# A two-layer graph network: expert outputs scaled and added in memory by scatters, in place of a combine pass

## The chip, the cores and the metric

The kernel runs on one core of a Trainium2 chip. The metric is device time in microseconds (us) of one launch. The programs of the five engines (TensorE = PE, VectorE = DVE, ScalarE = ACT, GpSimd = POOL, SyncE = SP) are written by hand, with semaphores between them.

## What is computed

Two layers act on 6250 node rows of 256 floats. Each adds to the rows a graph part over 100000 edges and a dense part; then a feed-forward part with experts is added. The change touches the end of layer 0 and the beginning of layer 1:

```python
# layer 0, feed-forward: 8 experts, each token goes to its best two
x = x + _L0_ffn_ref(_layernorm(x), gamma, beta, Wr, br, W1, b1, W2, b2)
#   routes  = top 2 of (xe @ Wr + br), shares = softmax over the two
#   output  = sum over the two of share * (gelu(xe @ W1[e] + b1[e]) @ W2[e] + b2[e])
xn = _layernorm(x)
x = x + _L1_gnn_ref(xn, edge_index, W, att_src, att_dst, bias) + _L1_mix_ref(xn, w_qkv, ...)
```

Layer 1's first stage multiplies the normalised rows with the graph weights, and, scaled by a function of their norm (an arctanh), with the weights of the mixer.

## The kernel before

The rows lie in 49 tiles of 128 (`T = 49`, 6272 rows with the padding), and stay in SBUF as `g.xn`, [128, 49, 256], from stage to stage. Stages are blocks that run one after the other: all engines meet at the end of each, and where `clear_semaphores` (L69 to L76) stands between two, SP sets the semaphores to zero while the others wait.

**layer0_routes** (L1018 to L1215). VectorE normalises a tile into `xe` (L1102, a ring of four), SP stores it to `xe_table` in memory (L1058), TensorE turns it (L1190) and multiplies it with the routing weights (L1196). The next tile but three waits for its store (L1101). Then VectorE picks two experts for each token, and finds for each (token, choice) a slot: experts are given blocks of 256 slots (`SLOTS`), 56 blocks in all (`BLOCKS`), since that is the most that any routing needs; slots that no token fills stay empty. `slot_token`, the token of each slot, is made by 14 rounds (`GROUPS`) over seven tiles each: VectorE builds two 0/1 matrices (L1167, L1169) and multiplies one with the token numbers (L1172), TensorE multiplies them (L1213, `r_slots`, 112 columns) and sums over all rounds. Two buffers each: round n waits for TensorE's round n-2 (L1165).

**layer0_experts** (L1218 to L1337). For each block POOL gathers 256 rows of `xe_table` by `slot_token`, in two indirect transfers of 128 rows (L1266), TensorE turns them (L1306), ScalarE copies, TensorE multiplies up (L1316), ScalarE applies gelu, TensorE multiplies down (L1327), VectorE adds the bias (L1295, `y`), SP stores 256 KB to `y_table` (L1254) and loads the weights of the block four ahead (L1248, L1249, a ring of four, 1154 KB a block). TensorE's order is written out: up(i), turn(i+1), down(i-1).

**layer0_combine** (L1340 to L1374). For each of the 49 tiles POOL gathers the two rows of each token from `y_table` (L1357); VectorE adds them to `g.xn`, each times its share (L1365, L1367), and takes mean and variance (L1369, L1371). TensorE has nothing to do here.

**layer1_projections** (L1377 to L1571). SP loads the weights (L1408 to L1412). VectorE makes the scale factors of all 49 tiles at once from mean and variance (L1459 to L1504: some 50 dependent instructions on [128, 49]), ScalarE gives two logarithms, then VectorE folds the attention vectors into the weights (L1508, L1510). After that comes a loop over tiles: VectorE writes `c_pair`, the row under two scalings (L1518, L1519, in `rows`), TensorE turns it (L1553), ScalarE copies, TensorE multiplies (L1564, L1568), VectorE takes the own scores (L1526 to L1534, tile t), ScalarE copies two results out (L1448 to L1453), VectorE takes statistics of them (L1537), SP stores them. VectorE's step is: `rows(t + 2)`, own scores of t, statistics of t. `over_tiles` (L137) writes five tiles out and puts 44 into a hardware loop of two tiles.

## Time and profile before

| | |
|---|---|
| median of 3 runs | 4693.44 us (4693.31 to 4706.97) |
| profiled execution: its time | 4692.84 us |
| its span | 4690.9 us |
| mean granted clock of TensorE | 0.842 of full |
| busy: PE, DVE, ACT, POOL | 3460.8, 2810.4, 1445.8, 2520.2 us |
| routes, from | 1654 us |
| experts, from | 1786 us |
| combine, from | 2216 us |
| projections of layer 1, from | 2349 us |
| last stage, from | 2585 us |

Times in the profile are us from the span's start. A busy time is the time in which an engine had an instruction in work; idle time counts only where the next stage waits for it. The share of busy time over the span mixes stages of different kinds, so each stage is to be read by itself. L12 is line 12 of the kernel before; in the changed kernel most lines have moved by a few.

### The profile page before, as it was taken

The page shows a single profiled execution, that of the slowest core. Times are in us where ns is not written, and L with a number is a line of the kernel's source. Part 1 is how long each engine was busy: PE and PEld are TensorE (multiplying, and loading weights), DVE is VectorE, ACT ScalarE, POOL GpSimd, SP SyncE. Part 2 cuts the span into 40 slices and gives each one's busy share as a digit, 9 for nine tenths or more (in the row PEclk, how much of TensorE's full clock was granted, in tenths as well). Part 3 has the DMA queues.
Part 4 walks back from the last instruction along what each step waited for, and adds up shares of the span by engine and source line. Part 5 has one row for each costly group of instructions (what it writes and reads, how often), then busy time and mean ns, then how long its engine had stood idle before and what let it go on. Part 6 is the DMA issues. An engine that isn't in the chain of part 4 may idle for free. (4 is left out here: it accounts for less than half of the span.)

```text
span 4690.9 us, 66816 instructions
## 1 busy us (share of the span) xinstructions
PE 3460.8 (74%) x18715; PEld 2871.3 (61%) x18715; DVE 2810.4 (60%) x7857; ACT 1445.8 (31%) x3675; POOL 2520.2 (54%) x2788
## 2 busy tenths in 40 slices
PE   0496778778777768998079277777777777777777
PEld 0275666666666667887079266666666666666665
DVE  5454566666666552001655477777777777777775
ACT  0152111111111132332033244444444444444443
POOL 0004777777777602222700566667666666666662
PEclk9998999899989959999589577778777787778777
DMA  3103333333333315665334322222222222222221
GB/s 122 28 31 93 102 100 101 101 101 100 101 102 101 83 56 181 233 233 181 100 103 126 95 80 78 76 69 80 78 74 80 75 76 71 79 73 80 77 73 22
DMA packets 271825, 447.14 MB, mean 95 GB/s; under 512 B 50545, under 2 KB 193356, under 8 KB 271628
## 3 DMA queue, kind: packets, MB, share of 16 engines
q0 software_dynamic: 94752, 264.28, 20.2%
q1 hardware_dynamic: 176987, 181.84, 12.1%
q8 instruction: 39, 0.64, 0.1%
q14 instruction: 47, 0.38, 0.0%
HBM read 386.02 MB, written 66.36 MB: 96 GB/s over the span
## 5 line engine op out<-in xcount | busy, mean ns | idle before, releaser
L1767 POOL DMA_INDIRECT e_messages<-att_table,e_sources x882 | 863.6, 979 | 309.9 <-issue 265.7
L785 POOL DMA_INDIRECT b_messages<-sup_table,b_sources x882 | 855.6, 970 | 287.0 <-issue 228.1
L948 PE MATMUL b_agg<-b_messages,b_spread 128*128 128x256 f32 x1764 | 480.6, 441 | 193.0 <-DMA b_messages<-sup_table,b_sources 193.0
L948 PEld LDWEIGHTS b_agg<-b_messages,b_spread 128*128 128x128 f32 x1764 | 392.9, 226 | 280.9 <-issue 189.4
L2208 PE MATMUL e_aggps<-e_messages,e_spread 128*128 128x260 f32 x1764 | 473.6, 435 | 10.9 <-DVE e_messages L2012 10.9
L2208 PEld LDWEIGHTS e_aggps<-e_messages,e_spread 128*128 128x128 f32 x1764 | 383.5, 221 | 109.3 <-issue 26.4
L1750 POOL TENSOR_SCALAR e_rootin<-e_norm 128x1 f32<-128x1 f32 x147 | 221.1, 1504 | 305.9 <-ACT e_squares L1869 143.2
L1266 POOL DMA_INDIRECT d_rows<-xe_table,slot_token x112 | 106.0, 946 | 410.1 <-PE d_turn L1306 260.3
L845 DVE TENSOR_SCALAR b_spread<-node,e_dst,e_weight 128x128 f32<-128x128 f32 x882 | 237.0, 357 | 103.5 <-PE b_agg L948 74.3
L2011 DVE TENSOR_TENSOR e_messages<-e_messages,e_ex 128x2304 f32<-128x2304 f32 x98 | 250.2, 2553 | 47.8 <-ACT e_ex L1838 47.8
L1295 DVE TENSOR_TENSOR d_y<-d_down,d_w 128x512 f32<-128x512 f32 x56 | 38.7, 691 | 388.2 <-PE d_down L1327 388.2
L825 ACT COPY b_gathered<-b_agg 128x256 f32<-128x256 f32 x49 | 18.3, 373 | 724.0 <-PE b_agg L948 724.0
L1753 POOL TENSOR_TENSOR e_r<-e_rootin,e_exponent 128x1 f32<-128x1 f32 x147 | 194.0, 1319 | 26.9 <-POOL e_rootin L1750 26.9
L994 PE MATMUL b_up<-b_h1t,b_w 128*128 128x128 f32 x1568 | 188.1, 278 | 22.6 <-ACT b_h1t L830 22.6
L1327 PE MATMUL d_down<-d_w,d_hidden 128*128 128x256 f32 x896 | 202.5, 379 | 0.0
L994 PEld LDWEIGHTS b_up<-b_h1t,b_w 128*128 128x128 f32 x1568 | 178.7, 192 | 34.2 <-ACT b_h1t L830 34.2
L955 PE MATMUL b_down<-b_w,b_hidden 128*128 128x256 f32 x784 | 177.5, 379 | 1.7 <-ACT b_hidden L834 1.2
L1327 PEld LDWEIGHTS d_down<-d_w,d_hidden 128*128 128x128 f32 x896 | 166.0, 190 | 20.3
L1869 ACT ACTIVATE e_squares<-e_mixed 128x512 f32<-128x512 f32 x49 | 31.0, 632 | 448.6 <-DVE e_mixed L2054 448.6
L2049 DVE RECIPROCAL e_divisor<-e_divisor 128x512 f32<-128x512 f32 x49 | 164.3, 3353 | 3.6
L955 PEld LDWEIGHTS b_down<-b_w,b_hidden 128*128 128x128 f32 x784 | 145.2, 190 | 20.0 <-ACT b_hidden L834 1.4
L834 ACT ACTIVATE b_hidden<-b_up,b_b 128x128 f32<-128x128 f32 x392 | 112.0, 368 | 136.5 <-PE b_up L994 136.5
(443 smaller groups left out, 7824.0 us busy)
## 6 DMA issues: line engine op xcount, KB each, us to landing
d_w<-L_ffn_down SPq DMA_DIRECT2D x56, 640.0 KB, 4.8
d_w<-L_ffn_up SPq DMA_DIRECT2D x56, 514.0 KB, 3.7
conv<-c_conv SPq DMA_DIRECT2D x49, 384.0 KB, 2.8
e_conv<-conv SPq DMA_DIRECT2D x49, 384.0 KB
y_table<-d_y SPq DMA_DIRECT2D x56, 256.0 KB, 2.1
b_messages<-sup_table,b_sources POOLq DMA_INDIRECT x882
e_messages<-att_table,e_sources POOLq DMA_INDIRECT x882
att_table<-c_table SPq DMA_DIRECT2D x49, 134.0 KB, 1.8
```

The lines of the kernel that those rows point to most:

```text
L785: pool.indirect_dma_start(messages[:, b, j, :], None, g.sup_table[:, :], bass.IndirectOffsetOnAxis(ap=sources[:, b, j:j + 1], axis=0)).the ...
L845: last = dve.tensor_scalar(spread[:, half, j, :], g.node[:, :], g.e_dst[:, e], g.e_weight[:, e], ALU.is_equal, ALU.mult)
L948: last = pe.matmul(agg_ps[:, 0:D], spread[:, half, j % HALF, :], messages[:, b, j, :], start=j == 0, stop=j == STEPS - 1)
L955: last = pe.matmul(down_ps[:, 0:D], hidden[:, c, :], w_2[:, c, :], start=c == 0, stop=c == FF // P - 1)
L994: last = pe.matmul(up_ps[u][:, (o % 4) * P:(o % 4 + 1) * P], w_1[:, c, o * P:(o + 1) * P], h1_t[:, c, :], start=c == 0, stop=c == 1)
L1327: last = pe.matmul(down_ps[i % 2][:, r * D:(r + 1) * D], hidden[:, i % 2, c, r * P:(r + 1) * P], w_2[:, i % WB, c * D:(c + 1) * D], start= ...
L1750: pool.tensor_scalar(root_in[:, :], x, low, None, op).then_inc(s[bounded], 1)
L1753: last = pool.tensor_tensor(out, root_in[:, :], exponent[:, :], ALU.pow)
L1767: pool.indirect_dma_start(messages[:, b, j, :], None, g.att_table[:, :], bass.IndirectOffsetOnAxis(ap=sources[:, b, j:j + 1], axis=0)).the ...
L2011: dve.tensor_tensor(features, features, e.rearrange("p (j h) -> p j h", h=4).unsqueeze(3).broadcast_to([P, HALF, 4, 64]), ALU.mult)
L2049: dve.reciprocal(divisor[:, :, :], divisor[:, :, :])
L2208: last = pe.matmul(agg_ps[:, 0:D + 4], spread[:, j, :], messages[:, b, j, 0:D + 4], start=j == 0, stop=j == STEPS - 1)
```

## The change

- **Routes.** At the start SP stores all of `g.xn` (6272 KB) into a new table `x2_table`, with 256 more rows for empty slots. The products of a round become two: token numbers times the 0/1 matrix, now on POOL, and shares times the same matrix, on VectorE; TensorE sums both (224 columns). So each slot gets its token and its share. The shares are made ahead of the rounds. At the end VectorE makes `slot_row`: the token's row, or one of the 256 spare rows where the slot is empty.
- **Experts.** VectorE adds the bias into `y_plain`, then multiplies each half by the slots' shares into `y` (a ring of `YB = 5`). POOL adds `y` into `x2_table` by two accumulating scatters a block, `LAG = 3` blocks behind its gathers; each block's scatters wait until those of the block before have landed. SP's store is gone.
- **Combine.** Removed. Mean and variance are taken in the projections.
- **Projections.** SP first loads the rows back from `x2_table`, seven transfers of seven tiles, ahead of the weights. VectorE folds the weights first, takes the statistics of tiles 0 to 6, makes their scale factors (`norms(0)`, `scales(0)`), and starts the tiles. The statistics of the rest (`arrive`) stand three to a step in steps 0 to 4, then two; the scale factors of tiles 7 to 20 are made at the end of step 4 and in step 5, those of 21 to 48 at the end of step 18 and in step 19. All engines' loops over tiles are written out.

```diff
 layer0_routes
+            sp.dma_start(g.x2_table[0:NP, :].rearrange("(t p) n -> p t n", p=P), g.xn[:, :, :]).then_inc(s["x1_out"], 16)
             for t in range(T):
                 sp.wait_ge(s["xe_ready"], t + 1)
...
+            for n in range(GROUPS):
+                t0 = n * GROUP % T
+                pool.wait_ge(s["hits_ready"], n + 1)
+                pool.tensor_tensor(cols_of[:, n % 2, :, 0, :], hits[:, n % 2, :, :],
+                                   token[:, t0:t0 + GROUP].unsqueeze(2).broadcast_to([P, GROUP, SLOT_TILES]), ALU.mult).then_inc(s["tokens_ready"], 1)
...
-                dve.tensor_tensor(cols_of[:, n % 2, :, :], g.node[:, 0:SLOT_TILES].unsqueeze(1).broadcast_to([P, GROUP, SLOT_TILES]),
-                                  pos_hi[:, at].unsqueeze(2).broadcast_to([P, GROUP, SLOT_TILES]), ALU.is_equal)
+                dve.tensor_tensor(hits[:, n % 2, :, :], g.node[:, 0:SLOT_TILES].unsqueeze(1).broadcast_to([P, GROUP, SLOT_TILES]),
+                                  over_slots(pos_hi[:, at]), ALU.is_equal).then_inc(s["hits_ready"], 1)
                 dve.tensor_tensor(rows_of[:, n % 2, :, :], g.node[:, :].unsqueeze(1).broadcast_to([P, GROUP, P]),
                                   pos_lo[:, at].unsqueeze(2).broadcast_to([P, GROUP, P]), ALU.is_equal)
-                dve.drain()
-                dve.tensor_tensor(cols_of[:, n % 2, :, :], cols_of[:, n % 2, :, :],
-                                  token[:, t0:t0 + GROUP].unsqueeze(2).broadcast_to([P, GROUP, SLOT_TILES]), ALU.mult).then_inc(s["pairs_ready"], 1)
+                dve.wait_ge(s["hits_ready"], n + 1)
+                dve.tensor_tensor(cols_of[:, n % 2, :, 1, :], hits[:, n % 2, :, :], over_slots(share[:, at]), ALU.mult).then_inc(s["pairs_ready"], 1)
...
 layer0_experts
-                sp.dma_start(g.y_table[i * SLOTS:(i + 1) * SLOTS, :].rearrange("(r p) n -> p r n", p=P), y[:, i % 2, :, :]).then_inc(y_out[i % 2], 16)
...
+            def scatter(i):
+                pool.wait_ge(s["y_ready"], i + 1)
+                if i >= 1:
+                    pool.wait_ge(scattered, 16 * SUB * i)
+                for r in range(SUB):
+                    pool.indirect_dma_start(g.x2_table[:, :], bass.IndirectOffsetOnAxis(ap=g.slot_row[:, i * SUB + r:i * SUB + r + 1], axis=0),
+                                            y[:, i % YB, r, :], None, compute_op=ALU.add).then_inc(scattered, 16)
...
+                if i >= LAG:
+                    scatter(i - LAG)
+            for i in range(BLOCKS - LAG, BLOCKS):
+                scatter(i)
+            pool.wait_ge(scattered, 16 * SUB * BLOCKS)
...
+                dve.tensor_tensor(y_plain[:, i % 2, :, :], down_ps[i % 2][:, :].rearrange("p (r n) -> p r n", r=SUB),
+                                  w_2[:, i % WB, HC * D:HC * D + D].unsqueeze(1).broadcast_to([P, SUB, D]), ALU.add)
+                dve.drain()
+                if i >= YB:
+                    dve.wait_ge(scattered, 16 * SUB * (i - YB + 1))
+                for r in range(SUB):
+                    last = dve.tensor_scalar(y[:, i % YB, r, :], y_plain[:, i % 2, r, :], g.slot_share[:, i * SUB + r:i * SUB + r + 1], None, ALU.mult)
+                last.then_inc(s["y_ready"], 1)
...
-def layer0_combine(nc, g):
...
 layer1_projections
+        SHARES = [slice(0, 7), slice(7, 21), slice(21, T)]
...
+            for n in range(T // GROUP):
+                sp.dma_start(g.xn[:, n * GROUP:(n + 1) * GROUP, :],
+                             g.x2_table[n * GROUP * P:(n + 1) * GROUP * P, :].rearrange("(t p) n -> p t n", p=P)).then_inc(s["rows_in"], 16)
             sp.dma_start(w_att[:, :, 0:D], g.w["L1_gnn_W"].rearrange("(c p) n -> p c n", p=P)).then_inc(s["weights"], 16)
...
+            def arrive(t):
+                dve.wait_ge(s["rows_in"], 16 * (t // GROUP + 1))
+                dve.bn_stats(stats[:, t % 2, :], g.xn[:, t, :])
+                dve.drain()
+                dve.bn_aggr(mv[:, t, :], stats[:, t % 2, :])
+
             def rows(t, b):
+                for n in range(1, len(SHARES)):
+                    if t == SHARES[n].start:
+                        dve.drain()
+                        scales(n)
+                        dve.drain()
...
-            over_tiles(dve, step)
+            for t in range(T):
+                early = SHARES[0].stop + 3 * t if t < 5 else SHARES[1].stop + 1 + 2 * (t - 5)
+                for k in range(early, min(early + (3 if t < 5 else 2), T)):
+                    arrive(k)
+                step(t, t % 2)
+                for n in range(1, len(SHARES)):
+                    if t + 3 == SHARES[n].start:
+                        dve.drain()
+                        norms(n)
```

`norms(n)` and `scales(n)` are the instructions of L1459 to L1486 and of L1488 to L1504, over the tiles of one share.

The order of instructions on the engines, at three places. First POOL, in the kernel before, at the end of the experts and the start of the combine (`d_rows` are the gathered rows of the experts, `f_rows` those of the combine):

```order
L1266 DMA d_rows<-xe_table,slot_token 128x256 [waits d_turned_done]
L1266 DMA d_rows<-xe_table,slot_token 128x256
L1266 DMA d_rows<-xe_table,slot_token 128x256 [waits d_turned_done]
L1266 DMA d_rows<-xe_table,slot_token 128x256
L1220 UNCONDITIONAL_BRANCH
L1351 UNCONDITIONAL_BRANCH [waits barrier_Pool_Activation_PE_DVE_SP_gather]
L1357 DMA f_rows<-y_table,places 128x256 x8
L1357 DMA f_rows<-y_table,places 128x256 [waits f_added]
```

and in the changed kernel, from the start of the experts:

```order
L1281 UNCONDITIONAL_BRANCH [waits barrier_Pool_Activation_PE_DVE_SP_gather]
L1295 DMA d_rows<-xe_table,slot_token 128x256 x8
L1288 DMA x_table<-d_y,slot_row 6528x256 [waits d_y_ready]
L1288 DMA x_table<-d_y,slot_row 6528x256
L1295 DMA d_rows<-xe_table,slot_token 128x256 [waits d_turned_done]
L1295 DMA d_rows<-xe_table,slot_token 128x256
L1288 DMA x_table<-d_y,slot_row 6528x256 [waits rows_gathered4,d_y_ready]
L1288 DMA x_table<-d_y,slot_row 6528x256
```

Each pair of gathers is now followed by a pair of scatters, which waits for y and for the scatters before it.

Second SP, at the start of the projections, before:

```order
L72 UNCONDITIONAL_BRANCH
L1406 UNCONDITIONAL_BRANCH [waits barrier_Pool_Activation_PE_DVE_SP_release]
L1408 DMA c_watt<-L_gnn_W 128x2x256
L1409 DMA c_att<-L_gnn_att_src 128x256
L1410 DMA c_att<-L_gnn_att_dst 128x256
L1412 DMA c_wconv<-L_mix_w_qkv 128x2x768
L1416 DMA att_table<-c_table 128x268 [waits c_table_ready]
L1418 DMA conv<-c_conv 128x6x128 [waits c_conv_ready]
```

and now:

```order
L74 UNCONDITIONAL_BRANCH
L1409 UNCONDITIONAL_BRANCH [waits barrier_Pool_Activation_PE_DVE_SP_release]
L1412 DMA nodes<-x_table 128x7x256 x7
L1414 DMA c_watt<-L_gnn_W 128x2x256
L1415 DMA c_att<-L_gnn_att_src 128x256
L1416 DMA c_att<-L_gnn_att_dst 128x256
L1418 DMA c_wconv<-L_mix_w_qkv 128x2x768
L1422 DMA att_table<-c_table 128x268 [waits c_table_ready]
L1424 DMA conv<-c_conv 128x6x128 [waits c_conv_ready]
```

Seven loads of rows stand ahead of the four loads of weights.

Third DVE, one step of the projections' loop, before:

```order
L1518 TENSOR_SCALAR c_pair<-nodes,x_mean,c_rstd 128x256 [waits c_turned_done]
L1519 TENSOR_SCALAR c_pair<-nodes,x_mean,c_rstdlog 128x256
L1526 COPY c_own<-c_attps 128x8 [waits c_projected]
L1527 COPY a_dst<-c_attps 128x4
L1532 TENSOR_TENSOR c_table<-c_own 128x4 [waits c_table_out1]
L1534 SCALAR_TENSOR_TENSOR c_table<-c_table 128x4
L1537 BN_STATS conv_stats<-c_conv 128x6 [waits c_conv_ready]
L1537 BN_STATS conv_stats<-c_conv 128x6 x5
```

and now, the last one of the three `arrive` of a step and what follows:

```order
L1535 BN_STATS c_stats<-nodes 128x6 [waits c_rows_in]
L1537 BN_AGGR c_mv<-c_stats 128x2
L1549 TENSOR_SCALAR c_pair<-nodes,c_mv,c_rstd 128x256 [waits c_turned_done]
L1550 TENSOR_SCALAR c_pair<-nodes,c_mv,c_rstdlog 128x256
L1557 COPY c_own<-c_attps 128x8 [waits c_projected]
L1558 COPY a_dst<-c_attps 128x4
L1563 TENSOR_TENSOR c_table<-c_own 128x4 [waits c_table_out0]
L1565 SCALAR_TENSOR_TENSOR c_table<-c_table 128x4
L1568 BN_STATS conv_stats<-c_conv 128x6 [waits c_conv_ready]
L1568 BN_STATS conv_stats<-c_conv 128x6 x5
```

Two instructions for each arriving tile stand ahead of the pair.

## Rows read from the trace of the kernel before

**Rows 1.** Stages in windows: window, length, busy us of engines, PE clock, DMA share, GB/s
```profile
1800.00:2213.00 413.00, 410.97 (x2005) 361.18 (x2004) 38.59 (x56) 144.28 (x334) 96.44 (x102) 1.00 0.65 222
2368.00:2575.00 207.00, 199.90 (x1539) 188.52 (x1540) 117.51 (x566) 77.81 (x190) 0.00 (x0) 0.99 0.39 120
```

**Rows 2.** Timeline at both edges of the combine: start us, length us
```profile
2212.41 0.69 DVE L1295 TENSOR_TENSOR d_y<-d_down,d_w 128x512 f32<-128x512 f32 x1 [2.76 <-PE d_down L1327]
...
2341.73 0.43 DVE L1369 BATCH_NORM_STATS2 f_stats<-nodes 128x6 f32<-128x256 f32 x1
2342.23 0.18 DVE L1371 BATCH_NORM_AGGREGATE f_mv<-f_stats 128x2 f32<-128x6 f32 x1
...
2349.09 0.38 SPq L1408 DMA_DIRECT2D c_watt<-L_gnn_W  x1
```

**Rows 3.** DMA issues by line: count, KB each, median us to landing
```profile
nodes<-x SPq DMA_DIRECT2D x1, 6272.0 KB, 21.9
x_plus<-x SPq DMA_DIRECT2D x1, 6272.0 KB, 39.3
...
d_rows<-xe_table,slot_token POOLq DMA_INDIRECT x112, 3.3
f_rows<-y_table,places POOLq DMA_INDIRECT x98, 2.7
```

**Rows 4.** Timeline of the routes, first tiles
```profile
1655.65 0.47 SPq L1055 DMA_DIRECT2D r_br<-L_ffn_br  x1
...
1667.85 0.67 PE L1190 MATMUL r_turn<-ident,r_xe 128*128 128x128 f32 x2
```

**Rows 5.** Groups by line, 1740 to 1787 us: count, busy us, mean ns, idle before
```profile
L1213 PE MATMUL r_slots<-r_colsof,r_rowsof 128*128 128x112 f32 x196 | 28.0, 302 | 26.0 <-DVE r_colsof L1172 26.0
...
L1169 DVE TENSOR_TENSOR r_rowsof<-node,r_poslo 128x896 f32<-128x896 f32 x14 | 15.2, 1084 | 0.0
L1172 DVE TENSOR_TENSOR r_colsof<-r_colsof,r_token 128x784 f32<-128x784 f32 x14 | 13.7, 976 | 1.0
```

**Rows 6.** Timeline of the last stage, one stretch of DVE and POOL
```profile
3512.83 2.56 DVE L2011 TENSOR_TENSOR e_messages<-e_messages,e_ex 128x2304 f32<-128x2304 f32 x1 [0.53 <-ACT e_ex L1838]
3512.84 2.63 POOL L1750 TENSOR_SCALAR e_rootin<-e_norm 128x1 f32<-128x1 f32 x1 [2.31 <-ACT e_squares L1860]
```

**Rows 7.** Groups by line, POOL, whole span
```profile
L386 POOL COPY nodes<-a_xn 128x256 f32 x46 | 18.5, 402 | 177.9 <-DVE a_xn L423 177.9
L1750 POOL TENSOR_SCALAR e_rootin<-e_mv 128x1 f32<-128x1 f32 x49 | 16.7, 340 | 26.5 <-DVE e_mv L2075 23.1
```

**Rows 8.** Timeline of the experts, one block
```profile
2065.73 0.60 PE L1306 MATMUL d_turn<-ident,d_rows 128*128 128x128 f32 x4
...
2066.61 0.94 POOL L1266 DMA_INDIRECT d_rows<-xe_table,slot_token  x1 [5.15 <-PE d_turn L1306]
...
2067.86 0.94 POOL L1266 DMA_INDIRECT d_rows<-xe_table,slot_token  x1 [0.30 <-issue]
...
2069.83 0.69 DVE L1295 TENSOR_TENSOR d_y<-d_down,d_w 128x512 f32<-128x512 f32 x1 [6.66 <-PE d_down L1327]
```

**Rows 9.** Timeline, start of the projections, DVE
```profile
2349.42 0.25 DVE L91 TENSOR_SCALAR c_rstd<-c_var 128x49 int32<-128x49 int32 x1
...
2363.52 0.75 DVE L1508 TENSOR_TENSOR c_folded<-c_watt,c_att 128x256 f32<-128x256 f32 x2
...
2367.09 0.41 DVE L1518 TENSOR_SCALAR c_pair<-nodes,x_mean,c_rstd 128x256 f32<-128x256 f32 x1
```

**Rows 10.** Timeline, loop of the projections, DVE
```profile
2375.39 0.17 DVE L1526 COPY c_own<-c_attps 128x8 f32<-128x8 f32 x1 [5.60 <-PE c_conv L1568]
...
2379.40 0.17 DVE L1526 COPY c_own<-c_attps 128x8 f32<-128x8 f32 x1
...
2382.55 0.40 DVE L1518 TENSOR_SCALAR c_pair<-nodes,x_mean,c_rstd 128x256 f32<-128x256 f32 x1
...
2383.60 0.17 DVE L1526 COPY c_own<-c_attps 128x8 f32<-128x8 f32 x1 [0.33 <-PE c_conv L1568]
...
2578.93 0.17 DVE L1526 COPY c_own<-c_attps 128x8 f32<-128x8 f32 x1 [0.34 <-PE c_conv L1568]
```

## What I expect

> **What bounds the kernel now.** I read the stages in windows first, then the timeline at the edges of the stages that the change touches, then the groups by line and the landings of transfers inside them. In the experts TensorE is busy 410.97 of 413 us at full clock, 7.34 us a block for 56 blocks [rows 1]: the reader should see that nothing else matters there as long as it stays hidden. In layer 1's projections TensorE is busy 199.90 of 207 us, 4.08 us a tile [rows 1], but VectorE feeds it: its step is hardly shorter than TensorE's. Between the two lies the combine, in which TensorE does nothing. It runs from the last expert sum (2212.41) to the last statistics (2342.4), and the projections begin at 2349.09, some 6.5 us after, which is the clearing of semaphores between stages [rows 2]. All three and the routes ahead of them are in series, so each stage is summed by itself.
>
> **Part 1: the combine goes.** Before, from the start of the last y (2212.41) to the start of the projections (2349.09) it is 136.7 us [rows 2]. After, the last y costs its 0.69 us and two scalings of 0.4 us that overlap a little, 1.5 us. The scatter of block 54 becomes ready at 2210.5, two issues of 1.25 us apart [rows 8], and lands some 3.3 us after its second one, 2215; then block 55's two, the second begun at 2216.3, landed at 2219.5. With 6.3 us of clearing the projections begin at 2225.5 to 2226. **Gain 123.6 us.**
>
> **Part 2: experts.** Per block POOL issues two gathers and two scatters, 4 x 1.25 = 5.0 of 7.34 us [rows 8]. Where the scatter of j is queued ahead of the gather of j+4: y(j) is ready 1.5 us after the block boundary, the scatters take to 4.1, the gathers' second begins at 5.35 and lands at 8.7 by the 3.3 us of [rows 3]. TensorE turns it in the block after next, 7.34 + 3.9 = 11.2 us after that boundary (the turn lies 3.5 us ahead of the end of its block: 2065.73 against a y at 2069.83, [rows 8]). So 2.5 us are to spare. A block's scatters also wait for those of the block before: hidden while 1.25 us plus the landing stays below 7.34, so up to a landing of 6.1 us. No row shows an accumulating scatter. The nearest rows are the plain gathers, 2.7 us alone and 3.3 beside the weight loads [rows 3]; below that nothing can be faster, above it I let the landing go to twice, 6.6. I take 3.3 to 4.5, as it moves the same rows and only reads the target besides: **0 us**. The weight loads wait for y, 0.8 us later than before, with a block to spare; the store that SP no longer issues was hidden too.
>
> **Part 3: routes.** (a) The 6272 KB store of the rows is issued on SP ahead of the 49 small stores, at 1656.1. The two large copies of the start show that a queue serves one after the other: 21.9 us for the first (with 782 KB ahead), and the second 17.9 us behind it [rows 3]. So 20 us, between 17.9 and 21.9. VectorE's fifth xe waits for the first small store, now at about 1677; TensorE turned that tile at 1667.85 [rows 4]. **+10.** (b) The slot groups: 14 rounds of three VectorE instructions of 0.98, 1.08 and 0.97 us, 2.94 us a round; TensorE's 28.0 us lie beside them, and doubled columns make at most 4.0 us a round [rows 5]. New is a POOL product of 128x784 that reads SBUF while VectorE has instructions with two SBUF inputs. The trace shows what happens to such a pair: a one-element POOL operation, 0.34 us at other places [rows 7], takes 2.63 us when it begins beside a 2.56 us product of VectorE [rows 6]. It waited for the whole instruction. So I sum POOL's time in: each round the product waits for VectorE's second instruction, and VectorE's third waits for the product. The price of the product: a POOL copy of 256 columns takes 402 ns [rows 7], so 1.23 us for 784 with one input, and twice that as the upper end; between them 1.8. **14 x 1.8 = +25**, ends 17 and 34 (0 if VectorE isn't held up, see the rivals). (c) Shares ahead of the loop, eight small instructions at its end, TensorE's longer last round: 0.8 + 1.5 + 1.1 = **+3.4**.
>
> The Trainium skill, SBUF — State Buffer, section Who interferes with whom, makes this a rule in both directions: a VectorE instruction with two SBUF inputs and a GpSimd one that reads SBUF exclude each other for the whole instruction, whoever comes first. For the direction in which VectorE waits, I have only that page; if it failed, (b) would be about 5 us and not 25. The price by GPSIMD Engine Reference, section 3.1, is 4497 ns for a tensor_tensor of 2048 float32, from which I estimate 1.7 us for 784; with it (b) would be 24.
>
> **Part 4: start of the projections.** Before, from 2349.1 to the first pair it is 18.0 us: norms and scales 14.1 us (49 columns), folding the weights 3.6 us [rows 9]. After, seven row loads of 896 KB stand ahead of the four weight loads in SP's queue, and VectorE's first instruction is the folding. 6272 KB take 18 to 19.5 us [rows 3], the weights' 1280 KB another 5 to 7: folding begins at 25.6 instead of not waiting at all. Then 3.6 us folding, seven statistics of 0.62 us (0.50 from one instruction to the next, [rows 2], and 0.12 to the next tile) = 4.3, and 53 dependent instructions on 7 columns: 13.0 us, a tenth less than at 49 columns. The first pair comes at 46.8: **+28.8 us.**
>
> **Part 5: loop of the projections.** Before, 203.5 us from the first own score (2375.39) to the last (2578.93) [rows 10]. A VectorE step is 3.15 us from the own scores to the next pair (it waits for ScalarE in between), and 0.72 us for the pair [rows 10]: 3.87 against TensorE's 4.08. There is no room for what is put in. Steps 1 to 4 carry three statistics: 5.73 us each, 22.9. The second norms and scales are 13.2, and reach step 5 with two statistics: 18.3. Steps 6 to 18: twelve of 5.11 and one of 4.49, 65.8. The third norms and scales, 13.7, reach step 19: 17.6. TensorE meanwhile has one tile of work and stands; it turns and projects the next in 4.6 us, and I allow 2 more for a lower clock after the stop. Then 27 tiles at 4.1 us, written out and so without the loop's jumps (110.4), and the last, which has no turn, 3.6. With 1.7 us for TensorE's slow tile after the first stop it is 247 us: **+43.4 us.**
>
> **Sum:** -123.6 + 0 + 10 + 25 + 3.4 + 28.8 + 43.4 = -13 us. The profiled execution took 4692.84 us (span 4690.9), the median of the runs is 4693.44; 0.3%, which is what a measurement can tell from no change, is 14 us. Forecast **4680**.
>
> **Rivals.**
> A. VectorE isn't held up by POOL's product. For it: POOL's copy lies beside VectorE in the first projections with nobody slower, but there VectorE reads one SBUF operand. Against it: [rows 6]. Then 25 becomes 5: 4680 - 20 = **4660**.
> B. The scatters bind the experts. Each block waits for the scatter before, on POOL, and behind the waiting scatter stand the next gathers, for which TensorE waits. Price 56 x (1.25 + landing - 7.34). It gives back the gain from a landing of 6.3 us on; at twice the gather's, 6.6, it is +28.6: **4709**, and +107 more than the forecast at 8 us (4787). For it: add in memory needs a read of the target and a write behind it. The Trainium skill, Collectives: The Full Stack, section Why ReduceScatter is half of AllGather, says that a reducing transfer reads two sources and moves at half the rate; by that only the moving part of the landing doubles. Against it: the queue has 35% of its engines' time free [rows 1].
> C. The projections' statistics fill gaps rather than lengthen steps, and the weights come in between the row loads. Then part 4 is +15 and part 5 +27: 4680 - 30 = **4650**. Against it: VectorE's order is fixed, and the queue's order shows in [rows 3].
> D. The change does nothing net because the compiler's order differs: excluded, the instruction order shows every piece.
>
> **How the numbers follow.** Forecast (within 12 us of 4680) 0.50, A 0.22, B 0.16, C 0.12. Faster by more than 0.3% (below 4679) takes 0.22 of the forecast's half, and A and C nearly whole: 0.54. Slower by more than 0.3% takes B without its mildest part and a little of the forecast: 0.17. The rest, 0.29, is no difference. The forecast's own range is 4668 to 4694; the range reaches down through A, to 4648, and up to B's mild end, 4712.
>
> **What would show it.** Right: projections begin some 85 us earlier than before; a slot round of 4.7 us with POOL's product at 1.8 to 2.9 us; blocks at 7.34 us with TensorE idle only at the ends; folding at 25 us into the projections, waiting for the weights; TensorE idle for 10 us twice in the loop, and steps of 5.1 us between. Wrong: TensorE waiting for gathered rows in the experts, POOL waiting for landed scatters; slot rounds of 3 us; a first pair at 30 us.

## The result, and the profile after

| | us |
|---|---|
| before, median of 4 runs | 4693.38 (4688.43 to 4706.97) |
| after, median of 4 runs | 4768.66 (4763.03 to 4778.20) |
| after / before | 1.0158, 95% interval 1.0132 to 1.0184 |
| profiled execution after | 4774.04 (span 4772.2), before 4692.84 (4690.9) |

The change makes the kernel 1.6% slower, where 4680 us was forecast, with a range of 4648 to 4712. The windows of the stages, over each kernel's own edges, tell where the time went. The experts, the projections and the loop of the last stage, after:

```profile
core 0: us, PE busy (x) PEld busy (x) DVE busy (x) ACT busy (x) POOL busy (x), PEclk, DMA share, GB/s
1815.00:2273.00 458.00, 422.32 (x2016) 362.16 (x2016) 74.34 (x168) 149.10 (x337) 290.48 (x224) 0.98 0.77 209
2281.00:2580.00 299.00, 209.19 (x1568) 196.35 (x1568) 174.36 (x852) 81.73 (x203) 0.00 (x0) 0.87 0.36 113
2862.00:4680.00 1818.00, 1376.40 (x7479) 1097.18 (x7478) 1296.46 (x3361) 793.58 (x1890) 1182.40 (x1259) 0.77 0.26 73
```

The third row is the loop of `layer1_outputs`, the last stage, between the first and the last of its 22 closing branches on VectorE. The same 21 passes in the kernel before:

```profile
2862.00:4598.00 1736.00, 1347.66 (x7478) 1083.58 (x7477) 1287.97 (x3360) 789.10 (x1890) 1181.26 (x1262) 0.79 0.28 76
```

The first thing to see is that both loops begin at the same time, 2862 us. Up to there the change has neither cost nor gained anything. Then the same instructions (7478 matmuls, 3360 of VectorE) take 82 us longer, in a stage whose code the diff does not touch. The two last stages take 2184 and 2102 us from first to last instruction; all of the slowdown is in them.

Where in a pass does it lie? The timeline of VectorE at the end of a pass, first after:

```profile
3289.46 1.06 DVE L2171 SCALAR_TENSOR_TENSOR e_result<-e_m,e_weightx,e_result 128x256 f32<-128x256 f32 x2
3294.05 0.43 DVE L2119 BATCH_NORM_STATS2 e_stats<-nodes 128x6 f32 x1 [3.54 <-issue]
3294.55 0.18 DVE L2121 BATCH_NORM_AGGREGATE e_mv<-e_stats 128x2 f32<-128x6 f32 x1
```

and the same place before:

```profile
3271.53 1.04 DVE L2125 SCALAR_TENSOR_TENSOR e_result<-e_m,e_weightx,e_result 128x256 f32<-128x256 f32 x2
3273.30 0.43 DVE L2073 BATCH_NORM_STATS2 e_stats<-nodes 128x6 f32 x1 [0.72 <-issue]
```

L2119 waits for no semaphore that the profile shows, hence "issue"; it is the first instruction behind the loop's closing branch. The DMA queues in the loop (packets, MB, share) say what VectorE waits for. After:

```profile
q0 software_dynamic: 36193, 103.51, 21.0%
q1 hardware_dynamic: 45024, 27.79, 5.3%
q14 instruction: 105, 0.86, 0.2%
```

Before, the same loop has the first two kinds alone, and not one instruction packet. 105 packets in 21 passes are five a pass, of 8 KB each. The queue does not name the engine whose code it brings. That these are VectorE's is read from two things: they stand at the same VectorE instructions in pass after pass, and they move when instructions are added to VectorE's program alone (below). Set against VectorE's records in the trace, drains, semaphore and register instructions included, they read as follows (an instruction takes 64 bytes of program, by 8 KB and the 128 records between two packets):

```
position in the pass, counted from the closing branch (-299 is the loop's start)
after    -257   -128    -2    |  +1    +4
us       2963.9 3003.0 3033.8 | 3035.1 3037.7
branch to next instruction: after 3.19 us (mean of 22), before 0.29 us
one pass:                   after 86.59 us,             before 82.66 us
```

Before, two packets are fetched at -208 and -79 ahead of the first closing branch, none in the 21 passes behind it, and the next one 47 instructions behind the last branch. (Two more packets, at -163 and -40, stay where they are when VectorE's program is moved by 40 or 64, so they are another engine's.) After, at -257, -128 and -2, VectorE crosses into the next 128 instructions of its program, and each time a packet is fetched. The last crossing is two instructions ahead of the branch back. The two packets behind the branch are the loop's first ones, which VectorE needs now and waits for. 3.93 us a pass in 21 passes are 82.5 us, the whole excess.

The Trainium skill, Runtime: NRT & Kernel Launch, section Instruction fetch mechanics, states that an engine's instruction store is a FIFO, refilled in blocks of 16 KiB, and that a taken branch whose target lies outside of the window of two pages "forces a DMA fetch of the target page before execution can continue". The trace agrees on the wait: 3.19 us against 0.29. It differs on the size: VectorE's packets here are of 8 KB (another instruction queue, q8, moves packets of 16 KB), and the measurement decides.

### The profile page after: what moved, and what is told of

It reads as the page before. It is cut to its first block and busy times, and to the rows that moved or that the text cites. A ratio compares the mean times of both kernels' runs of the same rounds, so it can differ in the third digit from the quotient of the medians.

```text
span 4772.2 us, 65936 instructions
## 1 busy us (share of the span) xinstructions
PE 3523.0 (74%) x18715; PEld 2903.2 (61%) x18715; DVE 2834.5 (59%) x7981; ACT 1452.5 (30%) x3679; POOL 2651.5 (56%) x2817
## 5 line engine op out<-in xcount | busy, mean ns | idle before, releaser
L2254 PE MATMUL e_aggps<-e_messages,e_spread 128*128 128x260 f32 x1764 | 492.0, 448 | 10.9 <-DVE e_messages L2058 10.9
L2254 PEld LDWEIGHTS e_aggps<-e_messages,e_spread 128*128 128x128 f32 x1764 | 396.4, 228 | 116.5 <-issue 27.5
L1796 POOL TENSOR_SCALAR e_rootin<-e_norm 128x1 f32<-128x1 f32 x147 | 231.8, 1577 | 373.2 <-ACT e_squares L1915 210.7
L1327 DVE TENSOR_TENSOR d_yplain<-d_down,d_w 128x512 f32<-128x512 f32 x56 | 38.8, 692 | 374.2 <-PE d_down L1365 374.2
L1288 POOL DMA_INDIRECT x_table<-d_y,slot_row x112 | 178.9, 1597 | 133.7 <-DMA x_table<-d_y,slot_row 71.3
L1799 POOL TENSOR_TENSOR e_r<-e_rootin,e_exponent 128x1 f32<-128x1 f32 x147 | 194.1, 1320 | 28.6 <-POOL e_rootin L1796 28.6
L1365 PE MATMUL d_down<-d_w,d_hidden 128*128 128x256 f32 x896 | 203.5, 381 | 0.0
L2287 PE MATMUL e_f<-e_wres,e_mixedt 128*128 128x256 f32 x392 | 136.7, 509 | 33.0 <-ACT e_mixedt L1919 33.0
```

Source lines behind the costliest of these rows:

```text
L1365: last = pe.matmul(down_ps[i % 2][:, r * D:(r + 1) * D], hidden[:, i % 2, c, r * P:(r + 1) * P], w_2[:, i % WB, c * D:(c + 1) * D], start= ...
L1796: pool.tensor_scalar(root_in[:, :], x, low, None, op).then_inc(s[bounded], 1)
L1799: last = pool.tensor_tensor(out, root_in[:, :], exponent[:, :], ALU.pow)
L2254: last = pe.matmul(agg_ps[:, 0:D + 4], spread[:, j, :], messages[:, b, j, 0:D + 4], start=j == 0, stop=j == STEPS - 1)
L2287: last = pe.matmul(f_ps[1][:, 0:D], mixed_t[:, c, :], w_res[:, c, :], start=c == 0, stop=c == 3)
```

## The experiments

**Is it the position of the code?** Theory P holds that VectorE's buffer keeps a loop that touches three of its 8 KB packets and loses one that touches four. Theory M is the nearest rival, another placement of the tables in device memory. All four kernels have one edit, in the kernel before or in the changed one; the count is 40, 64, 64, 128. VectorE waits there for the experts' first block, so the drains hide: the first y comes at 1812.8 us with 64 of them and at 1812.7 without.

```diff
 def layer0_experts(nc, g):
         @block.vector
         def _(dve):
+            for _ in range(64):
+                dve.drain()
```

`b_pad40`, the kernel before with 40 drains:

> The kernel before with 40 more drains on VectorE at the head of its experts' program, where it waits some 20 us anyway. Theory P (pages): VectorE fetches its code in packets of 8 KB, 128 instructions; the loop of the last stage survives in its buffer when it touches three packets and not when it touches four. Before, VectorE's code crosses into a new packet 208 and 80 instructions ahead of the loop's closing branch; 40 more move that to 248 and 120, and a third crossing would come 8 after the branch: still three packets. So no change: 4690 to 4700 us, no instruction fetches between 2900 and 4600 us. Theory M (memory): the last stage of the changed kernel is slower because its tables lie elsewhere in device memory. Then this is 4690 to 4700 as well.

Measured: 4694.64 us (4687.66 to 4708.79, 10 runs), ratio to the kernel before 0.9999 (0.9987 to 1.0012); no fetch in the 21 passes, 82.55 us each. VectorE's packets come at -244 and -128 ahead of the first closing branch, the third 8 instructions behind the last.

`b_pad64`, 24 drains more:

> The same with 64 drains, 24 more. Theory P: the third crossing comes 16 instructions ahead of the closing branch, the loop touches four packets, its first is gone when the branch returns to it; 22 passes of the loop each stall about 3.1 us at the branch and lose 3.5 to 4 us in all: 4765 to 4780 us, five fetches of 8 KB in each pass. Theory M: 4690 to 4700.

Measured: 4773.38 us (4770.71 to 4777.55), ratio 1.0156 (1.0139 to 1.0173). The loop's instruction queue, and five packets a pass at -275, about -145 and -17, then +1 and +4 to +10, 86.62 us a pass:

```profile
q14 instruction: 105, 0.86, 0.2%
```

`a_pad64`, the changed kernel with 64 drains:

> The changed kernel with 64 more drains on VectorE at the same place. Its crossings lie 256, 129 and 3 instructions ahead of the closing branch; 64 more move them to 320 (outside of the loop), 193 and 67: three packets. Theory P: the stall goes, 4685 to 4695 us, which would be the change's own effect with the code position out of the way, and no fetches in the loop. Theory M: 4760 to 4775, as the changed kernel.

Measured: 4702.08 us (4693.18 to 4713.80, 10 runs), ratio to before 1.0011 (0.9997 to 1.0024). The queues of its loop hold data alone:

```profile
q0 software_dynamic: 36107, 103.26, 21.7%
q1 hardware_dynamic: 44880, 27.66, 5.8%
```

It was expected at 4685 to 4695, so the median is 7 us above; the stall is gone as expected (0.28 us at the branch, 82.66 us a pass), and what is above lies ahead of the loop: in its profiled execution, itself at the upper end of its runs, the experts took 472.5 us where the changed kernel's took 458.3. Why they vary by so much between executions was not traced.

`a_pad128`, the changed kernel with a whole packet of drains:

> The changed kernel with 128 drains, a whole packet, so every crossing lies where it lay. Theory P: 4763 to 4780 us as without them, five fetches a pass. If it is 4690, any added instruction cures it and not the position. Theory M: 4763 to 4780 too.

Measured: 4762.32 us (4753.06 to 4776.32), ratio 1.0134 (1.0108 to 1.0160), crossings at -257, -129 and -2, 85.84 us a pass. More drains than `a_pad64`, and slow again: it is the position modulo 128. Theory M falls, as `b_pad64` is slow with the tables where they were. That the position decides is shown in both directions: 24 drains that do nothing cost the old kernel 1.6%, and 64 of them give the changed one 1.4% back. That the buffer holds three packets and loses four is the reading that fits; every stalled run also has its third crossing at most 17 instructions ahead of the branch, and no loop of another length was tried.

**The change without the code position.** The rest is done on the changed kernel with the 64 drains. In the experts POOL's timeline (these lines and the next are of the changed kernel without drains) shows four issues a block, and a wait for the scatter before:

```profile
2065.78 1.62 POOL L1288 DMA_INDIRECT x_table<-d_y,slot_row  x1 [0.81 <-DMA x_table<-d_y,slot_row]
2067.70 1.59 POOL L1288 DMA_INDIRECT x_table<-d_y,slot_row  x1 [0.30 <-issue]
2069.59 1.02 POOL L1295 DMA_INDIRECT d_rows<-xe_table,slot_token  x1 [0.30 <-issue]
2070.92 0.98 POOL L1295 DMA_INDIRECT d_rows<-xe_table,slot_token  x1 [0.30 <-issue]
```

The waits of 1860 to 2210 us (total, times, longest) show who pays. After:

```profile
POOL x_table L1288 <- DMA x_table<-d_y,slot_row: 59.6, 32, 3.0
PEld d_turn L1344 <- DMA d_rows<-xe_table,slot_token: 22.7, 31, 1.6
PE d_turn L1344 <- DMA d_rows<-xe_table,slot_token: 11.4, 21, 1.2
```

An adding scatter takes 1.60 us to issue and 5.4 us to land. `e_plain` and `e_two` ask which part of that counts.

```diff
 # e_plain
-                                            y[:, i % YB, r, :], None, compute_op=ALU.add).then_inc(scattered, 16)
+                                            y[:, i % YB, r, :], None).then_inc(scattered, 16)
 # e_two: x3_table like x2_table, one semaphore for each
-                if i >= 1:
-                    pool.wait_ge(scattered, 16 * SUB * i)
+                if i >= 2:
+                    pool.wait_ge(scattered[i % 2], 16 * SUB * (i // 2))
                 for r in range(SUB):
-                    pool.indirect_dma_start(g.x2_table[:, :],
+                    pool.indirect_dma_start((g.x2_table, g.x3_table)[i % 2][:, :],
```

> The changed kernel with the 64 drains, and the experts' scatters write the scaled outputs instead of adding them, so the first choice's or the second's value alone ends in a row and x1 is lost; the waits stay. Theory S (the adding itself is slow): with it the issue takes 1.6 us and the landing 5.4, so the chain from one scatter over its landing to the next is 1.9 + 5.4 + 0.2 = 7.5 us a block, over TensorE's 7.3; without it issue and landing fall to those of the gathers, 1.0 and 3.3 us, the chain is 4.8, and the experts take 426 to 432 us from first to last instruction, where they took 458 to 472. Theory Q (the queue: two more transfers a block through POOL's queue, added or not): issue 1.6 and landing 5.4 stay, and the experts take 455 to 470.

Measured for `e_plain`: experts 434.8 us from first to last instruction (2.8 above the range of theory S), 4674.25 us in all, ratio 0.9940 (0.9922 to 0.9959). The groups of POOL (count, busy us, mean ns, idle before):

```profile
L1288 POOL DMA_INDIRECT x_table<-d_y,slot_row x87 | 86.2, 991 | 122.6 <-DVE d_y L1335 66.2 <-DMA x_table<-d_y,slot_row 41.4 <-issue 15.0
L1295 POOL DMA_INDIRECT d_rows<-xe_table,slot_token x88 | 85.8, 974 | 26.8 <-issue 26.2 <-DMA x_table<-d_y,slot_row 0.3 <-PE d_turn L1346 0.3
```

The issue fell to 0.99 us as expected, but the landing only from 5.4 to 4.9, not to 3.3; the gathers of this run land in 4.0. So a scatter beside the weight loads lands late with or without the adding, and the adding's price is the 0.61 us more of each issue and 0.5 us of landing. By these medians the chain is 1.92 + 5.4 + 0.2 = 7.5 us with the adding, beside TensorE's 7.3, and 6.4 without. Whether the chain sets the pace this run alone does not tell.

> The changed kernel with the 64 drains; even blocks' scatters add into the table of rows, odd blocks' into a second table whose sum with the first is left out, so that a scatter waits for the one two blocks before it. Theory S with the wait as the binding part: POOL's work is 2 x 1.9 + 2 x 1.33 = 6.5 us a block, below 7.3, no wait for a landing is left on POOL, and the experts take 426 to 435 us. If the landing of the adding scatters itself holds up others (their packets slow the weight loads and gathers), they stay at 445 us or more with TensorE waiting for gathered rows or weights.

Measured for `e_two`: experts 446.5 us, 4680.74 us, ratio 0.9967 (0.9944 to 0.9990). POOL's waits for a landing fell to 2.6 us, but now the scatters of two blocks can be under way together, and the landing rose to 6.8 us while TensorE's weight loads still waited 14.9 us for gathered rows, for 22.7 in the changed kernel (its matmuls' own 8.1 us lie beside these: from the first y to the last it is 15.4 us longer than before). Against `a_pad64` and `p_onelot`, 472.5 and 459.1 us, the wait for the scatter before is part of the cost; 20 us over the 426 of before remain without it. POOL's wait is now one for y, with the next gathers behind it:

```profile
POOL x_table L1288 <- DVE d_y L1336: 68.3, 45, 5.5
```

Neither branch of the expectation was whole.

`f_lag4` (below) changes only where the scatters stand in POOL's order.

**The projections.** VectorE's longest wait after, and one step of its loop with three statistics in it:

```profile
DVE c_folded L1528 <- DMA c_wconv<-L_mix_w_qkv: 36.4, 1, 36.4
```
```profile
2341.36 0.41 DVE L1535 BATCH_NORM_STATS2 c_stats<-nodes 128x6 f32<-128x256 f32 x1
2341.84 0.18 DVE L1537 BATCH_NORM_AGGREGATE c_mv<-c_stats 128x2 f32<-128x6 f32 x1
...
2343.07 0.38 DVE L1549 TENSOR_SCALAR c_pair<-nodes,c_mv,c_rstd 128x256 f32<-128x256 f32 x1
2343.37 0.41 DVE L1550 TENSOR_SCALAR c_pair<-nodes,c_mv,c_rstdlog 128x256 f32<-128x256 f32 x1
2343.69 0.16 DVE L1557 COPY c_own<-c_attps 128x8 f32<-128x8 f32 x1
...
2349.48 0.16 DVE L1557 COPY c_own<-c_attps 128x8 f32<-128x8 f32 x1
```

A step is 5.79 us here, from L1557 to L1557, against TensorE's 4.08 a tile [rows 1]. Two steps are much longer, 18.77 and 18.07 us: they carry the norms and scales of a lot, a chain of small instructions one behind the other. Its ends in the first of the two:

```profile
2358.27 0.18 DVE L1475 TENSOR_SCALAR c_var<-c_mv 128x14 f32<-128x14 f32 x1
...
2372.82 0.18 DVE L1524 TENSOR_TENSOR c_rstdlog<-c_s,c_rstd 128x14 f32<-128x14 f32 x1
```

```diff
 # p_wfirst: the seven row loads behind the four weight loads, a semaphore for each lot of rows
 # p_onelot: that, and
-        SHARES = [slice(0, 7), slice(7, 21), slice(21, T)]
+        SHARES = [slice(0, T)]
...
-                early = SHARES[0].stop + 3 * t if t < 5 else SHARES[1].stop + 1 + 2 * (t - 5)
-                for k in range(early, min(early + (3 if t < 5 else 2), T)):
-                    arrive(k)
```

> The changed kernel with the 64 drains; in layer 1's projections the four weight loads are issued ahead of the seven row loads. Theory W (the wait for the weights behind the rows is on the path): folding starts some 10 us in instead of 36; statistics then wait for the first lot of rows, some 10 us; the first pair comes at 27 us instead of 43, the stage takes 280 to 285 us instead of 300. Rival: the rows, now behind 1280 KB, become the wait, the stage stays within 5 us of 300.

Measured: folding 9.3 us in, first pair 29.7 us in, stage 287.5 us, 4680.52 us in all, ratio 0.9962 (0.9943 to 0.9982). Theory W holds, some 3 us smaller than expected. The stage explains 13.6 of the 21.6 us between this median and that of `a_pad64`; the experts, whose code is the same in both, took 459.0 us here and 472.5 there.

> As p_wfirst, and all 49 statistics, norms and scales are made ahead of the loop, none in it. Theory L (what is put into VectorE's steps lengthens the loop by 41 us, more than it saves ahead of it): the statistics follow the rows and end at 25 to 28 us, norms and scales 15, first pair at 42 us, the loop 203 to 206, the stage 252 to 258 us. Rival, on which the three lots rest (VectorE has room in the loop): the loop of the changed kernel is long for another reason, TensorE's clock after its stops; the loop stays at 235 or more and the stage takes 285 to 300 us.

Measured: first pair 55.1 us in (49 statistics at 0.57 us follow the folding, where I had them hidden beside the landing rows), loop 196.7 us from first to last own score, stage 263.6 us; 4653.32 us, ratio 0.9901 (0.9872 to 0.9930). The loop's window:

```profile
2340.00:2540.00 200.00, 199.65 (x1558) 189.62 (x1556) 116.61 (x572) 77.87 (x191) 0.00 (x0) 1.00 0.42 127
```

TensorE is busy without a gap at its full clock. Theory L holds: the edit puts 25 us ahead of the loop and takes 48 out of it. More than half of the 48 is not statistics: the two steps of 18.77 and 18.07 us are gone, 28.6 us over two of 4.1. A lot's norms and scales cost VectorE 13 to 15 us for 7 columns, for 14 or for 49, so three lots cost two such chains more than one. The rival, a slow TensorE after its stops, is not tested by this run, since the stops go too. The stage's window before settles it, beside the one after that is shown at the top:

```profile
2350.00:2582.00 232.00, 203.86 (x1568) 192.19 (x1568) 134.71 (x645) 80.85 (x199) 0.00 (x0) 0.95 0.38 116
```

TensorE is busy for 209.2 us in the changed kernel and 203.9 before, so a lower clock accounts for some 5 of the 40.6 us by which the loop grew; the rest is TensorE standing idle.

**Routes, POOL's order, and all together.** These three start from `p_onelot`.

```diff
 # f_lag4
-LAG = 3
+LAG = 4
 # f_routes: the store of the rows behind the loop of 49 stores, and for POOL's product on ScalarE
+                for k in range(GROUP):
+                    last = act.activation(cols_of[:, n % 2, k, 0, :], hits[:, n % 2, k, :], ACT.Identity, scale=token[:, t0 + k:t0 + k + 1])
+                last.then_inc(s["tokens_ready"], 1)
 # f_all: both
```

> p_onelot with LAG 4 for 3: a block's scatters are queued behind the gathers of four blocks later instead of three, so POOL no longer stands before a y that is not made while a gather is due. Theory K (two chains: the landing of one scatter to the next, 7.5 us a block on average, and the gathers that stand behind a scatter with 1.7 us to spare, so that each long landing reaches TensorE): with the slack a block longer only the average is left, TensorE stops waiting for gathered rows, the experts take 432 to 445 us instead of 459, the kernel 4630 to 4640. Rival (the chain over landings alone sets the pace): 455 to 460 us, 4650 to 4656.

Measured: experts 436.3 us for 459.1, 4630.14 us, ratio 0.9867 (0.9852 to 0.9882). POOL waits for landings as before, and TensorE for no gathered rows any more:

```profile
POOL x_table L1288 <- DMA x_table<-d_y,slot_row: 54.0, 37, 3.1
```

The line `PE d_turn <- DMA d_rows` is gone from the waits. Theory K holds: 23 us of the experts' 32 came from the order on POOL, in which the next gathers stand behind a scatter that isn't ready. From the first y to the last it is 400.7 us here and 399.7 in `f_all`, as before the change (399.7); the profiles with `LAG = 3` and the same scatters have 425.3 to 438.3. So with the order put right the chain over landings doesn't hold TensorE up at all, and the 10 us that are left lie behind the last y, with the last scatters.

> p_onelot with two edits in the routes: the token product is made by ScalarE in seven activations a round instead of POOL's one product, and the large store of the rows is issued behind the 49 small ones. Theory H (POOL's product holds up VectorE's third instruction): that one falls from 2.27 to 0.97 us, the round from 4.08 to 3.0 or 3.1 us, 14 to 15 us in 14 rounds; if VectorE's 2.27 us were its own, from another access pattern, the round stays at 4.1. Theory Q (the large store delays the first small one): VectorE's fifth xe comes some 7 us earlier. Routes 136 to 140 us for 160, the kernel 4628 to 4638.

The groups of the slot rounds, 1750 to 1812 us, in the changed kernel:

```profile
L1086 POOL TENSOR_TENSOR r_colsof<-r_hits,r_token 128x784 f32<-128x784 f32 x14 | 31.9, 2278 | 120.9 <-DVE r_hits L1187 120.9
L1192 DVE TENSOR_TENSOR r_colsof<-r_hits,r_share 128x784 f32<-128x784 f32 x14 | 31.7, 2265 | 0.0
L1189 DVE TENSOR_TENSOR r_rowsof<-node,r_poslo 128x896 f32<-128x896 f32 x14 | 15.1, 1080 | 0.0
```

and VectorE's product (there L1194) in `f_routes`:

```profile
L1194 DVE TENSOR_TENSOR r_colsof<-r_hits,r_share 128x784 f32<-128x784 f32 x14 | 13.6, 968 | 0.0
```

Measured: 2.27 us fell to 0.97, the round from 4.2 to 3.2 us (means of 13), and from the first to the last xe it is 52.25 us for 59.8 (before the change 52.25); routes 138.8 us for 159.4; 4635.00 us, ratio 0.9869 (0.9849 to 0.9888). Both theories hold.

> Both of f_lag4 and f_routes together: they touch stages in series, so the gains add: experts 432 to 445, routes 136 to 140, 4605 to 4625 us, 1.6 to 1.9% below the kernel before. If they do not add (a later start of the row store's landing meets the experts' loads), 4625 to 4640.

Measured: **4604.43 us** (4601.73 to 4611.32, 5 runs), ratio 0.9816 (0.9802 to 0.9829); experts 435.5, routes 139.2, projections 263.9 us. The gains add, and the time is 0.6 us below the range expected. This version beats both kernels, by 1.8% and by more than 3%. With VectorE's loop at the wrong place it would stand, by an estimate from the 82.5 us above, at 4604 + 82.5 = 4687 us, which would have read as no change.

## Why the prediction was wrong, point by point

**The step that failed** is the sum: "All three and the routes ahead of them are in series, so each stage is summed by itself." It sums the stages whose code changes, and takes the last stage at nothing without a word. The profiled execution grew by 81.2 us; the last stage grew by 82.6 (2184.4 us for 2101.8), and all that lies ahead of it together shrank by 1.3. No rival named it. The trace of before had the signs: a loop of 299 VectorE records, packets of 8 KB in the instruction queue every 128 of them, and none in the loop. Counted in the records of the two traces, each loop body taken once, the loop starts 687 VectorE instructions later, 5 x 128 + 47, and the fetches have moved by 49 within a packet (-208 to -257, and +47 to -2). Such a count, made ahead, would have put the third crossing within a few instructions of the closing branch: it would have shown the risk, and not which way it falls. `b_pad40`, with a shift of 40, still runs free.

**The touched stages** came to -2 us up to the last own score (2576.86 after, 2578.93 before), where -13 was forecast:

| term | forecast | measured | from |
|---|---|---|---|
| 1: last y to projections | -123.6 | -121.7 | 15.0 us for 136.7 [rows 2] |
| 2: experts, first y to last | 0 | +25.6 | 425.3 us for 399.7 |
| 3: routes, to the first y | +38.4 | +27.4 | first y 1840.1 for 1812.7 |
| 4: first pair | +28.8 | +25.4 | 43.4 us for 18.0 [rows 9] |
| 5: loop | +43.4 | +40.6 | 244.1 us for 203.5 [rows 10] |

Between the first pair and the first own score there are 0.6 us more. That the sum comes within 11 us of the forecast is partly luck: the 25.6 us of part 2 are met by 17 in the parts 3, 4 and 5, the other way. Of these terms the 0 of part 2 was missed by most.

- Part 1 was right in mechanism and size.
- Part 2 was wrong, in the way of rival B in so far as POOL waits for landed scatters and TensorE for gathered rows. I took a landing of 3.3 to 4.5 us and an issue of 1.25; it was 5.4 and 1.92 (both with the 0.30 us between issues). B's price, 56 x (issue + landing - 7.34), at 1.92 and 5.4 gives next to nothing; the cost came through the 2.5 us that I called spare for the gathers. The longer issues alone take 1.3 of them, and single landings reach 7.2 us (scatters) and 7.3 (gathers). `f_lag4` shows that the slack was the cause; which of the long landings used it up is not told apart. A block is 7.27 us from y to y (399.7 / 55), not 7.34.
- Part 3: the hold-up of VectorE was right and rival A wrong (2.27 us against 0.97). A round grew from 2.94 us to 4.1 and not to 4.7: the product itself took some 1.4 us from the end of L1189 to its own end, near the lower end that I had from POOL's copy [rows 7]. The Trainium skill, GPSIMD Engine Reference, section 3.1, had led to an estimate of 1.7; the measurement decides. The product begins beside L1189, takes 2.28 with the wait, and L1192 ends 0.83 us behind it. The Trainium skill, SBUF — State Buffer, section Who interferes with whom, says that such a pair excludes each other for the whole instruction, VectorE as well as GpSimd; the trace agrees, with L1192 at 2.27 us beside the product and 0.97 without. The large store cost 7.6 us for the 10 forecast, from the first to the last xe (59.85 us for 52.25).
- Part 4 was right in mechanism; the weights landed 22.9 us into the stage, not 25.6, and its terms add up to 46.5, not 46.8. Part 5 as well: steps of 4.9 to 5.8 us with statistics in them, and 18.8 and 18.1 where a lot's norms and scales stand. So rival C was wrong.

The forecast of 4680 stands against 4702.08 for the change with the code position out of the way (`a_pad64`), ratio 1.0011: no difference that a measurement of this kernel can tell, where "faster" was given more than half.

## What to carry to other kernels

A long loop's speed can depend on where its code lies: before adding or taking away instructions ahead of one, count how far it moves, and when a stage that nothing touched grows, look for instruction packets in it and for "issue" behind its closing branch, and pad the engine's program with idle instructions to tell the two apart. Work put into a loop to be hidden needs room on the engine that does it, not on the one that bounds the stage. A chain of small dependent instructions costs nearly the same for few columns as for many, so cutting it into lots multiplies it. On a queue that also waits for landings, what the bounding engine needs next must stand ahead of that wait, with a step to spare.

## What the hardware showed that I had not expected

- VectorE's code comes in packets of 8 KB for 128 instructions. A loop of 299 that crosses at -208 and -79 from its branch is never fetched again; one that crosses at -257, -128 and -2 is fetched anew in each pass, five packets, with 3.2 us at the branch for 0.3, and 3.93 us a pass in all. The 1.0 us beyond the wait at the branch I did not trace.
- The boundary lies between a third crossing 8 instructions behind the branch (`b_pad40`, free) and one 2 ahead of it (the changed kernel, stalled); `b_pad64`, at -17, stalls too.
- An adding scatter of 128 rows takes GpSimd 1.60 us to issue against 0.99 without adding and 0.97 for a gather; it lands in 5.4 us against 4.9, both beside the weight loads, where a gather takes 3.3 (4.0 beside the plain scatters). So adding costs more at the issue, 0.61 us, than at the landing, 0.5.
